# A global attention and two local-attention layers on one core each: first local tokens loaded inside the global attention, the bias split of W2 moved behind it, and the last 42 columns of W1 packed as one weight tile

## What was changed

The identity matrix gets a semaphore of its own, so the first transposes no longer wait for the other constants. GpSimd asks for the first 512 local tokens (XBF) at tile 4 of the global attention, not behind all of W1's staging. The five small operations that split b2 run on VectorE behind the global attention's last piece, their store comes behind the last store of tokens, and ScalarE waits for that store ahead of the first write into RAW, which shares their memory. In the last chunk the 42 gate columns are put into the same weight tile as the 42 value columns (values at 0 to 41, gates at 64 to 105; what lies between is left over and is not read), so eight matmuls of 106 columns take the place of sixteen of 42; ScalarE reads the gates from partitions 64 to 105 of the value bank. The last pair of W1 is staged and loaded in three transfers for two.

```diff
+        add(f"b1p{l}", np.concatenate([np.zeros(64, np.float32), b1g[0:HLAST, HCH - 1]]))
...
-    return sum(2 if j % DCH == DCH - 1 else 1 for j in range(m % 2, m + 1, 2))
+    return sum(3 if j % DCH == DCH - 1 else 1 for j in range(m % 2, m + 1, 2))
...
-N_CW = 5 * 16
+N_CW = 4 * 16
...
 def pool_program(k, e):
-    e.dma_start(out=k.IDB[:, :], in_=D["IDENT"]).then_inc(s("cw"), 16)
+    e.dma_start(out=k.IDB[:, :], in_=D["IDENT"]).then_inc(s("cid"), 16)
...
+        elif qt == 4:
+            pool_xbf(k, e, 0)
...
     pool_w1(k, e, 0, DCH - 1)
-    pool_xbf(k, e, 0)
...
+def w1_parts(d):
+    if d < DCH - 1:
+        return [(0, 0, 256, 0, 0), (1, 0, 256, 1, 0)]
+    return [(0, 0, DLAST, 0, 0), (1, 0, 128, 1, 0), (1, 128, HLAST, 0, 192)]
...
 def sp_program(k, e):
         if t == 8:
-            e.wait_ge(s("b2d"), 5)
-            e.dma_start(out=k.scr_b2[:, :, :].rearrange("a p c -> p a c"), in_=k.B2H[:, :, :]
-                        ).then_inc(s("b2s"), 16)
...
+    e.wait_ge(s("b2d"), 5)
+    e.dma_start(out=k.scr_b2[:, :, :].rearrange("a p c -> p a c"), in_=k.B2H[:, :, :]).then_inc(s("b2s"), 16)
...
 def sp_w1(k, e, m):
-        for gate in range(2):
-            e.dma_start(out=dst[:, gate, :].rearrange("p (dc m) -> p dc m", m=256)[:, :, 0:DLAST],
-                        in_=k.scr_w1[l, d, gate].rearrange("p (dc m) -> p dc m", m=256)[:, :, 0:DLAST]
+        for _, _, w, place, o in w1_parts(d):
+            e.dma_start(out=dst[:, place, :].rearrange("p (dc m) -> p dc m", m=256)[:, :, o:o + w],
+                        in_=k.scr_w1[l, d, place].rearrange("p (dc m) -> p dc m", m=256)[:, :, o:o + w]
                         ).then_inc(s("w1l%d" % sl), 16)
...
 def pe_w1(k, e, f, c):
-        e.matmul(k.ps(b, 512, wd), k.W1X[:, w0:w0 + wd], rhs, start=(dc == 0), stop=(dc == DC - 1))
-        i = e.matmul(k.ps(b + 1, 512, wd), k.W1X[:, w0 + 2048:w0 + 2048 + wd], rhs,
+        if c == HCH - 1:
+            wp = 64 + HLAST
+            i = e.matmul(k.ps(b, 512, wp), k.W1X[:, w0:w0 + wp], rhs, start=(dc == 0), stop=(dc == DC - 1))
+            continue
+        e.matmul(k.ps(b), k.W1X[:, w0:w0 + 128], rhs, start=(dc == 0), stop=(dc == DC - 1))
+        i = e.matmul(k.ps(b + 1), k.W1X[:, w0 + 2048:w0 + 2176], rhs,
                      start=(dc == 0), stop=(dc == DC - 1))
...
 def pe_gpiece(k, e, piece):
             if q == 0:
-                e.wait_ge(s("cw"), N_CW)
+                e.wait_ge(s("cid"), 16)
...
+        if q == 0:
+            e.wait_ge(s("cw"), N_CW)
         e.wait_ge(s("gxt"), 4 * q + 4)
...
 def act_program(k, e):
+                    b = 2 * (c % 2) * 512
+                    wd, src = HLAST, k.PS[64:64 + HLAST, b:b + 512]
+                    bias = k.cp("b1p%d" % (f // NW), HLAST, 64)
...
 def act_slot(k, e, a, c):
+        if a == 0 and idx == 0:
+            e.wait_ge(s("b2s"), 16)
...
 def dve_global(k, e):
-        if qt == 0:
-            dve_bias(k, e)
     for piece in gout(NT - 1):
         dve_gpiece(k, e, piece)
+    dve_bias(k, e)
```

More of the change, by code:

```diff
@@ L492, in pool_wo @@
                     in_=k.D["wol"][l, kc * 128:(kc + 1) * 128, :]).then_inc(k.s("co"), 16)
+def w1_parts(d):
+    if d < DCH - 1:
+        return [(0, 0, 256, 0, 0), (1, 0, 256, 1, 0)]
+    return [(0, 0, DLAST, 0, 0), (1, 0, 128, 1, 0), (1, 128, HLAST, 0, 192)]
 def pool_w1(k, e, l, d):
-    w = 256 if d < DCH - 1 else DLAST
-    for gate in range(2):
-        c0 = gate * HID + d * 256
-        e.dma_start(out=k.scr_w1[l, d, gate].rearrange("p (dc m) -> p dc m", m=256)[:, :, 0:w],
+    for gate, c, w, place, o in w1_parts(d):
+        c0 = gate * HID + d * 256 + c
+        e.dma_start(out=k.scr_w1[l, d, place].rearrange("p (dc m) -> p dc m", m=256)[:, :, o:o + w],
                     in_=k.D["w1"][l, :, c0:c0 + w].rearrange("(dc p) m -> p dc m", p=128)
@@ L584, in sp_w1 @@
     if f % NW == 0:
-        e.wait_ge(s("ca%d_%d" % (l, d // 3)), 32 * min(3, DCH - d // 3 * 3))
+        e.wait_ge(s("ca%d_%d" % (l, d // 3)), 96 if d < 9 else 80)
     if m >= 2:
@@ L724, in pe_w1 @@
     b = 2 * (c % 2)
-    wd = 128 if c < HCH - 1 else HLAST
     if c % 2 == 0:
@@ L1129, in act_program @@
                     e.wait_ge(s("u"), m - 1)
-                e.activation(k.GEL[0:wd, (c % 2) * 512:(c % 2 + 1) * 512], k.ps(2 * (c % 2) + 1, 512, wd),
-                             AF.Gelu, bias=k.cp("b1g%d_%d" % (f // NW, c), wd)).then_inc(s("gel"), 1)
+                if c < HCH - 1:
+                    wd, src, bias = 128, k.ps(2 * (c % 2) + 1), k.cp("b1g%d_%d" % (f // NW, c))
+                else:
+                    b = 2 * (c % 2) * 512
+                    wd, src = HLAST, k.PS[64:64 + HLAST, b:b + 512]
+                    bias = k.cp("b1p%d" % (f // NW), HLAST, 64)
+                e.activation(k.GEL[0:wd, (c % 2) * 512:(c % 2 + 1) * 512], src, AF.Gelu, bias=bias
+                             ).then_inc(s("gel"), 1)
             if a < NATT:
```

## What the kernel has to compute

```python
# x: (8, 4096, 1024), one sequence per core
x = layernorm(x + causal_attention_one_head_of_64(x))       # the "global" attention
y = x
for l in range(2):                                          # two layers, 8 windows of 512 tokens each
    h = shift_token(y)
    q, k, v = split(h @ wqkv[l]); q = l2norm(q)*qs; k = l2norm(k)*ks; q, k = rotary_xpos(q, k)
    y = y + local_attention(q, k, v) @ wo[l]                # 8 heads of 64, the window and the one before
    h = layernorm(shift_token(y))
    a, g = split(h @ w1[l] + b1[l])                         # 1024 -> 2 x 2730
    y = y + (a * gelu(g)) @ w2[l] + b2[l]                   # 2730 -> 1024
out = layernorm(x + y)
```

## Where the time went without the edit

| what | value |
|---|---|
| median of the timed runs | 3372.23 us |
| the profiled execution: its time, its span | 3396.24 us, 3394.7 us |
| granted clock of the eight cores in it | 0.949 to 0.960 |
| PE / DVE / ACT / POOL busy | 90% / 48% / 37% / 7% |
| PE busy in the first four of 40 slices | 4, 7, 6, 6 tenths |
| chain that ended last, by engine | PE 69%, DVE 9%, DMA 8%, issue 7%, ACT 6% |
| loads of sb_W1X, issue to landing | median 5.0 us, 4.0 to 21.9 us |
| TensorE's idle time that such a load ended | 34.9 us, in 9 waits |

### One profiled run, no edit

How to read it: one execution, slowest core, us unless ns; L and a number is a source line. 1 busy time by engine, 2 the same in 40 slices (tenths; PEclk the granted TensorE clock), 3 DMA queues, 4 the chain that set the end, 5 groups by cost and what they waited for, 6 DMA issues and landing times.

```text
span 3394.7 us, 47364 instructions; the slowest of 8 cores (3360.7 to 3394.7 us)
## 1 busy us (share of the span) xinstructions
PE 3039.8 (90%) x14797; PEld 1328.2 (39%) x15088; DVE 1613.9 (48%) x2687; ACT 1268.7 (37%) x1814; POOL 223.4 (7%) x257
## 2 busy tenths in 40 slices
PE   4766679999999999999999898999999898999999
PEld 2332234444444444444344343434343443434343
DVE  5666434444453535353434345363545546254553
ACT  2455234334243434343433234343433334243431
POOL 6341100000000000000000100000000000000000
PEclk7898679999999999999999999999999999889999
DMA  6579633746455564635653744334353434325343
GB/s 155 141 152 144 148 107 126 156 125 144 117 146 141 137 150 134 139 120 139 151 149 124 184 131 132 128 106 158 113 156 120 150 123 131 108 96 156 119 165 104
DMA packets 222833, 460.52 MB, mean 136 GB/s; under 512 B 57614, under 2 KB 99214, under 8 KB 222592
## 3 DMA queue, kind: packets, MB, share of 16 engines
q1 hardware_dynamic: 141520, 380.30, 34.7%
q0 software_dynamic: 68768, 59.59, 14.0%
q10 hardware_dynamic: 12304, 17.58, 1.8%
HBM read 416.22 MB, written 106.27 MB: 154 GB/s over the span
## 4 chain that ended last, share of the span: by engine, by line
PE 69%; DVE 9%; DMA 8%; issue 7%; ACT 6%; SPq 1%; ACTq 1%; another core or an unknown queue 0%; DVEq 0%; POOL 0%; POOLq 0%
PE ps L738 17%; PE ps L739 16%; PE ps L762 11%; PE ps L780 6%; DMA sb_W1X<-scr_w 4%; PE ps L858 3%; PE ps L943 3%; PE ps L907 3%; DMA sb_XO<-scr_x 3%; PE ps L919 2%; ACT sb_AEX L1215 2%; PE ps L796 2%; DVE sb_MXT L1675 1%; PE ps L801 1%; PE ps L787 1%
## 5 line engine op out<-in xcount | busy, mean ns | idle before, releaser
L738 PE MATMUL ps<-sb_H,sb_W1X 128*128 128x512 bf16 (+1 forms) x2764 | 1071.8, 388 | 40.0 <-DMA sb_W1X<-scr_w 34.9
L739 PE MATMUL ps<-sb_H,sb_W1X 128*128 128x512 bf16 (+1 forms) x2756 | 1064.8, 386 | 19.8 <-DVE sb_U L1354 17.3
L1354 DVE SCALAR_TENSOR_TENSOR sb_U<-ps,sb_CP,sb_GEL 128x512 bf16<-128x512 f32 x352 | 263.6, 750 | 1017.5 <-ACT sb_GEL L1130 1017.1
L762 PE MATMUL ps<-sb_W2R,sb_U 128*128 128x512 bf16 (+1 forms) x2709 | 687.0, 383 | 8.4 <-issue 2.1
L1130 ACT ACTIVATE sb_GEL<-ps,sb_CP 128x512 f32<-128x512 f32 x352 | 241.2, 687 | 984.1 <-PE ps L739 983.6
L738 PEld LDWEIGHTS ps<-sb_H,sb_W1X 128*128 128x128 bf16 (+1 forms) x2816 | 280.0, 99 | 435.8 <-issue 150.9
L739 PEld LDWEIGHTS ps<-sb_H,sb_W1X 128*128 128x128 bf16 (+1 forms) x2816 | 280.3, 100 | 320.2 <-issue 35.1
L762 PEld LDWEIGHTS ps<-sb_W2R,sb_U 128*128 128x128 bf16 (+1 forms) x2816 | 243.4, 98 | 361.9 <-issue 145.1
L1215 ACT ACTIVATE sb_AEX<-ps 128x1024 bf16<-128x1024 f32 (+3 forms) x312 | 300.0, 988 | 107.4 <-PE ps L919 106.8
L780 PE MATMUL ps<-sb_HT,sb_QKVW 128*128 128x512 bf16 x992 | 249.1, 391 | 2.2 <-DVE sb_HT L1427 1.3
L1559 DVE TENSOR_TENSOR sb_AEX<-sb_AEX,sb_MASK 128x256 bf16<-128x256 bf16 (+1 forms) x312 | 112.6, 363 | 267.5 <-ACT sb_AEX L1215 265.9
(11 more groups left out here) (133 smaller groups left out, 2885.7 us busy)
## 6 DMA issues: line engine op xcount, KB each, us to landing
sb_W1X<-scr_w SPq DMA_DIRECT2D x160, 1024.0 KB, 5.0
sb_XR<-scr_x SPq DMA_DIRECT2D x64, 512.0 KB, 8.5
scr_a<-sb_XR SPq DMA_DIRECT2D x64, 512.0 KB, 4.7
sb_XF<-scr_a SPq DMA_DIRECT2D x64, 512.0 KB, 7.4
scr_w<-w POOLq DMA_DIRECT2D x40, 512.0 KB, 28.6
sb_XG<-x SPq DMA_DIRECT2D x32, 512.0 KB, 7.9
scr_x<-sb_XG SPq DMA_DIRECT2D x32, 512.0 KB, 8.3
sb_XBF<-scr_x POOLq DMA_DIRECT2D x64, 256.0 KB, 9.1
```

Of the source, the lines that this page charges most:

```text
L738: e.matmul(k.ps(b, 512, wd), k.W1X[:, w0:w0 + wd], rhs, start=(dc == 0), stop=(dc == DC - 1))
L739: i = e.matmul(k.ps(b + 1, 512, wd), k.W1X[:, w0 + 2048:w0 + 2048 + wd], rhs, start=(dc == 0), stop=(dc == DC - 1))
L762: i = e.matmul(k.ps(4 + half), k.U[0:rows, c * 512 + sb * 128: c * 512 + (sb + 1) * 128], k.W2R[0:rows, c * DM + half * 512: c * DM + (hal ...
L1354: e.scalar_tensor_tensor(out=k.U[0:wd, c * 512:(c + 1) * 512], in0=k.ps(2 * (c % 2), 512, wd), scalar=k.cp("b1a%d_%d" % (f // NW, c), wd), ...
```

## Measured

The kernel now needs 1.5% less time.

The changed kernel took 3325.58 and 3321.03 us, against 3371.87 to 3380.00 us in four runs of the kernel before: 0.9848 of the time, with a 95% interval of 0.9822 to 0.9874, or some 50 us less.

What follows compares the result with a forecast made beforehand. TensorE itself was taken to set the pace in chunk 21, and a single wait at two places of the global attention. Gains of 25 + 12 + 2 + 5 = 44 us gave 3328 us, 8 times in 10 between 3312 and 3346 us.

Steps and rivals of the forecast that it cites:

- Chunk 21: W1's last chunk: eight matmuls go, 1.73 us a block less 0.1 to 0.2 us; about 25 us in 16 blocks.
- Bias split: Global attention: the 12.79 us cast and TensorE's 11.22 us wait go, five operations take about 1 us; 12 us gained.
- First transposes: Start of global attention: they waited for MNEGQ until 18.04 us, though tokens were cast by 16.02 us; 2 us gained.
- Local start: Start of local blocks: TensorE's 16.68 us wait for XBF goes, but ScalarE is busy until 342.05 us; 5 us counted.
- The risk that did not come: W1's last pair, in three transfers, lands 3 us late in every block: 48 us given back, time 3376 us.

## Review

### Why the prediction was right, and where one term was off

The forecast was 3328 us, in a range of 3312 to 3346 us; the changed kernel took 3321.03 and 3325.58 us. The main cause of the gain is TensorE's time for the eight matmuls a block that chunk 21 of W1 no longer needs: 1.75 us in each of 16 blocks, some 28 of the 50 us. Behind it come two waits that went, one in the global attention's first tile and one where the local blocks begin, together some 22 us at the start of the first local projection.

- **Chunk 21, forecast 25 us: right.** From its first matmul to the first scores it took 3.57 us before and 1.82 us after. With the eight packed matmuls issued twice, all else as changed, blocks 0 and 7, the two that other waits disturb least, grew from 173.3 and 167.3 us back to 175.1 and 169.9 us (before: 175.2 and 169.1), and the mean of the eight cores' spans rose from 3307.9 to 3332.5 us: 24.6 us for 16 blocks. By the slowest core's median it was 31 us (3323.3 to 3354.4), with single runs scattering over more than 35 us. I had taken off 0.1 to 0.2 us a block because the scores would wait for chunk 20's product. That was the wrong place: the product ended at 736.07 us, just ahead of the scores at 736.24 us. A wait of 0.35 us came one step later, for VectorE's last rotation product, and the wait behind that fell from 0.82 to 0.61 us, so little was given back. Blocks 0 and 7 gained 1.9 and 1.8 us.
- **The matmul's price did not hang on the columns of its weights.** Sixteen of 42 columns started 0.217 us apart, eight of 106 took 1.82 us to the scores, and sixteen of 106, with the packed matmuls issued twice, started 0.216 us apart, at a granted clock of 1.00 (2.4 GHz) in these stretches. The Trainium skill's page "TensorE: Matmul & The Clock Gate", section "Back-to-back issue gap", gives about 216 ns for 512 moving elements from an isolated-gap formula. The trace agrees with that figure, and not with the 131 ns that the same section gives for a sustained stream.
- **Bias split, forecast 12 us: right.** With the split put back behind the first tile, the first local projection started at 348.5 us instead of 336.5 us (means of the eight cores). The reason was right as well: the first cast, of 64 elements a row, took 12.79 us before and 16.59 us in that run, and on all eight cores it ended 0.05 us behind GpSimd's run of casts and adds; behind the second tile, where GpSimd was idle, and behind the global attention it took 0.17 us. Not every VectorE operation is held up: the statistics, from SBUF to SBUF, took 0.69 us beside the same work of GpSimd. The Trainium skill's page "SBUF — State Buffer", section "SBUF: two separate sides", says that VectorE and GpSimd share one pair of ports, which a VectorE operation needs in a two-port mode or with two inputs in SBUF, that the pair is locked for a whole instruction, and that the loser waits altogether. The trace agrees, though no run shows which mode the cast was in, and it shows more: before, the cast did not get in between GpSimd's eight instructions, which followed each other without a gap.
- **First transposes, forecast 2 us: right in place, but not shown as a gain of its own.** They had waited for a constant behind the identity; they wait for GpSimd's fourth cast now, and the first tile ended 2.2 us earlier in the mean of the cores. With the bias at the first tile nothing of it was left: VectorE took over the global attention's last sums at 323.7 us, with the identity's own semaphore, and at 322.6 us in the kernel before, because the cast ends with GpSimd's run in any case. With both parts moved it did so at 311.3 us. So the 14 us forecast for the two came to 11.3 us; no run has the bias moved without the early transposes, so what they add stays open.
- **Local start, forecast 5 us: mis-sized; it was 11 us at the first projection.** The term was the time from ScalarE's last normalization to the end of the wait for the first local tokens on core 0, 347.53 - 342.05 = 5.5 us. Two things were missing in it. The transposes that follow the tokens moved under the normalizations too: on core 0 the first projection started 10.4 us behind the last normalization before, and 2.2 us behind it after the change, so that core 0 by itself had 8 us to gain. And core 0 waited less than most: 16.68 us, where the eight cores waited 14.56 to 26.48 us; in their mean the projection came 13.7 us behind the last normalization before and 2.3 us after. A further step failed as well, which cost the sum little: ScalarE, once free, was to wait for the new store of b2 behind the last tokens. The store was issued at 339.50 us, and ScalarE's first write into RAW at 344.81 us waited for the projection's matmuls. With the token load alone put back behind W1's staging the projection started at 347.9 us instead of 336.5 us, 11.4 us later, of which 9.1 us lie behind the last normalization. The mean of the cores' spans rose by only 1.8 us, within its scatter, so it is not shown that all 11 us reach the end.
- **The risk that did not come.** I feared that the third transfer of W1's last pair would land late. TensorE's idle time before loads of sb_W1X was 21.9 us in 8 waits, against 34.9 us in 9.

The total of 44 us, for 50 us measured, does not prove its terms: too little for the local start (5 for 11 us) and for the blocks (25 for some 28 us) was in part offset by too much for the global attention (14 for 11.3 us). Of the whole gain, the global attention and the local start brought the first projection from 358.7 to 336.5 us, 22 us (12.0 us for the bias and 11.4 us for the tokens when undone one at a time). The rest, 28 of the 50 us by the slowest core, falls to the blocks; by the mean of the cores' spans the gain is 43 us (3350.8 to 3307.9), and the rest 21 us. The kernel with the packed tile alone took 3358.57 and 3368.78 us, 12 us less than the kernel before on the same chip by the medians and 20.6 us by the mean spans; its blocks 0 and 7 were 173.3 and 167.3 us, as in the changed kernel. How much of these gaps is scatter stays open.

### What to carry to other kernels

Where a matmul's weight tile is narrow, it may cost as much as a full one, as here with 42, 106 or 128 columns, 0.216 to 0.217 us each: put two narrow tiles side by side and read the results from different partitions. Look for tiny operations with absurd durations, as a cast of 64 elements a row that takes 12.79 us; move them to where the engine that holds them up is idle, which here was one tile later as well as behind everything. A load that waits for nothing should not stand in its queue behind bulk transfers that are needed later: here that held up the first projection by 11 us. And a wait priced on one core may be the short one; look at all eight.

### What the runs showed of the hardware that I had not expected

- The same VectorE cast took 0.17 us with GpSimd idle and, over the cores and runs with the split behind the first tile, 10.54 to 16.59 us beside GpSimd's casts and adds, while VectorE's operation on PSUM and the tokens kept its 0.75 us and its statistics from SBUF their 0.69 us beside them.
- ScalarE's Gelu, with 42 rows of 512 elements, reads partitions 64 to 105 of PSUM and writes partitions 0 to 41 in 0.69 us; within the same partitions, before, it took 0.68 us.
- The load of the 512 tokens, issued at 276.66 us behind W1's staging on GpSimd's queue, let TensorE go on only at 347.53 us in the kernel before (core 0).
